# The routing's one-hot choice and its rank products placed behind four more score maxima

## What was changed

On VectorE the one-hot compare and its cast (lines 691 and 692) move from ahead of maxima 16 to 19 to behind them. On TensorE the two rank products move behind tiles 20 and 21 and shared products 24 and 25. VectorE's copy of the ranks moves from behind maximum 19 to behind maximum 21. The instructions themselves and their data are as before.

```diff
--- before.py
+++ after.py
@@ -688,17 +688,19 @@
             v_out(5)
             negmax_cut(0, 0)
             negmax_turn(0)
-            route(nc.vector.tensor_tensor(onehot, pick2, pickmax.unsqueeze(2).to_broadcast([P, NT, E]), ALU.is_equal))
-            nc.vector.tensor_copy(onehot_bf, onehot.rearrange("p t e -> p (t e)")).then_inc(onehot_ready, 1)
             for n in range(16, 18):
                 row_max(n, 1, n % 16)
             v_out(6)
             v_out(7)
             for n in range(18, 20):
                 row_max(n, 1, n % 16)
+            route(nc.vector.tensor_tensor(onehot, pick2, pickmax.unsqueeze(2).to_broadcast([P, NT, E]), ALU.is_equal))
+            nc.vector.tensor_copy(onehot_bf, onehot.rearrange("p t e -> p (t e)")).then_inc(onehot_ready, 1)
+            for n in range(20, 22):
+                row_max(n, 1, n % 16)
             dve.wait_ge(rank_psum, 1)
             nc.vector.tensor_copy(ranks.rearrange("p a t e -> p (a t e)"), ps[:, 7, 0:2 * NT * E]).then_inc(ranks_ready, 1)
-            for n in range(20, AHEAD):
+            for n in range(22, AHEAD):
                 row_max(n, 1, n % 16)
 
 
@@ -1186,15 +1188,15 @@
             pe.wait_ge(v_ready, 16)
             sgu_product(22)
             sgu_product(23)
+            max_pair(20)
+            sgu_product(24)
+            sgu_product(25)
             pe.wait_ge(onehot_ready, 1)
             pe.wait_ge(casts_ready, 1)
             pe.wait_ge(ones_ready, 2)
             pe.wait_ge(v_ready, 12)
             pe.matmul(ps[:, 7, 0:NT * E], before_bf[:, :], onehot_bf, start=True, stop=True)
             pe.matmul(ps[:, 7, NT * E:2 * NT * E], ones_bf[:, :], onehot_bf, start=True, stop=True).then_inc(rank_psum, 1)
-            max_pair(20)
-            sgu_product(24)
-            sgu_product(25)
             max_pair(22)
             sgu_product(26)
             sgu_product(27)
```

## What the kernel has to compute

```python
xn = _layernorm(x, axis=-1)                                  # x: 1024 tokens x 256
x = x + attn(xn) + ffn(xn)
# attn: q and k from a latent of 64, each half rotated; 16 heads of 16
scores = jnp.einsum('bhqd,bhkd->bhqk', q, k) / math.sqrt(HD)
out = jnp.einsum('bhqk,bhkd->bhqd', jax.nn.softmax(scores, axis=-1), v)
# ffn: 8 experts, TOP_K = 1, besides one shared expert
logits = x @ router_w.T
top_vals, top_idx = jax.lax.top_k(logits, TOP_K)
scores = sigmoid(top_vals at top_idx, -inf elsewhere)
routed = sum over e of (up * silu(gate)) @ down_proj[e], (gate, up) = (x * scores[:, e]) @ gate_up_proj[e]
shared = (silu(x @ shared_gate_w) * (x @ shared_up_w)) @ shared_down_w
```

## The kernel as it stood

| what | value |
| --- | --- |
| time, median of 3 runs | 343.86 us (343.85 to 345.53) |
| the profiled execution's own time | 344.85 us |
| its span in the profile | 343.1 us |
| TensorE matmul busy | 327.9 us (96%) |
| VectorE busy | 253.6 us (74%) |
| ScalarE busy | 219.0 us (64%) |
| GpSimd busy | 147.9 us (43%) |

### Profiler output for the unedited kernel

The page is one execution under the profiler, slowest core; times in us unless marked ns, Lnnn a source line. Parts: engine busy times, 40 slices in busy tenths (PEclk is TensorE's granted clock), DMA queues, the critical chain, the costliest instruction groups (busy, mean ns, idle before and its releaser), DMA issues.

```text
span 343.1 us, 6129 instructions
## 1 busy us (share of the span) xinstructions
PE 327.9 (96%) x2016; PEld 179.1 (52%) x2017; DVE 253.6 (74%) x311; ACT 219.0 (64%) x385; POOL 147.9 (43%) x144
## 2 busy tenths in 40 slices
PE   6899997998999999999999999999989999999994
PEld 2464564443333333433333333334878888888883
DVE  6457489688899999999999997193785756657123
ACT  1384213145888888888888889996665675666200
POOL 6208974143976030060603004143788844534062
PEclk9999999699999999999999999999999999999999
DMA  7843908349082196400013000744111111111044
GB/s 215 272 129 120 183 1 262 91 126 184 3 231 79 45 418 276 188 2 2 2 34 153 3 1 3 304 173 127 41 46 48 46 46 61 46 46 47 15 111 150
DMA packets 19590, 37.14 MB, mean 108 GB/s; under 512 B 4420, under 2 KB 11972, under 8 KB 18404
## 3 DMA queue, kind: packets, MB, share of 16 engines
q1 hardware_dynamic: 15312, 30.03, 27.6%
q0 software_dynamic: 1264, 4.06, 3.9%
q10 hardware_dynamic: 2992, 2.75, 2.6%
HBM read 26.39 MB, written 10.22 MB: 107 GB/s over the span
## 4 chain that ended last, share of the span: by engine, by line
PE 77%; DVE 9%; issue 6%; POOL 3%; DMA 2%; ACT 1%; POOLq 0%; ACTq 0%; DVEq 0%
PE ps L1214 21%; PE ps L1222 20%; PE ps L1058 7%; PE ps L1121 5%; PE ps L1324 5%; DVE negmax L646 4%; PE ps L1309 3%; PE ps L1306 3%; PE ps L1311 3%; POOL work L1020 2%; PE ps L1318 2%; DMA work<-sorted_y,dest_i 1%; PE ps L1100 1%; PE ps L1276 1%; PE ps L1045 1%
## 5 line engine op out<-in xcount | busy, mean ns | idle before, releaser
L646 DVE TENSOR_REDUCE negmax<-ps 128x1 f32<-128x1024 f32 x128 | 152.9, 1220 | 20.7 <-PE ps L1121 20.2
L522 ACT ACTIVATE probs<-ps 128x512 f32<-128x512 f32 x172 | 92.0, 601 | 13.6 <-PE ps L1214 10.1
L1121 PE MATMUL ps<-stacks 48*128 48x512 f32 x256 | 86.5, 452 | 4.1 <-DVE negmax L646 4.1
L1214 PE MATMUL ps<-stacks 50*128 50x512 f32 x256 | 88.7, 448 | 0.1
L1214 PEld LDWEIGHTS ps<-stacks 50*128 50x128 f32 x256 | 38.1, 184 | 58.9 <-ACT probs L522 35.2
L1222 PE MATMUL ps<-probs,v_ones 128*32 128x256 f32 (+1 forms) x568 | 51.8, 436 | 0.0
L522 ACT ACTIVATE resid<-ps 128x512 f32<-128x512 f32 x84 | 45.6, 603 | 7.7 <-PE ps L1214 6.6
L995 POOL TENSOR_TENSOR staged<-arena,staged 128x1024 fp32r<-128x1024 f32 x15 | 35.6, 2373 | 31.2 <-ACT staged L550 31.2
L1121 PEld LDWEIGHTS ps<-stacks 48*128 48x128 f32 x256 | 35.6, 188 | 16.4 <-DVE negmax L646 12.9
L550 ACT CAST staged<-arena 128x1024 fp32r x30 | 31.2, 1044 | 12.5 <-PE ps L1311 12.4
L1058 PE MATMUL ps<-work 128*128 128x512 f32 x64 | 35.1, 668 | 0.9 <-ACT probs L511 0.9
(11 more groups left out here) (146 smaller groups left out, 399.8 us busy)
## 6 DMA issues: line engine op xcount, KB each, us to landing
arena<-gate_up SPq DMA_DIRECT2D x8, 1024.0 KB, 6.7
arena<-down SPq DMA_DIRECT2D x8, 512.0 KB, 7.9
parts_k<-parts SPq DMA_DIRECT2D x8, 256.0 KB
parts_q<-parts SPq DMA_DIRECT2D x8, 256.0 KB
sorted_x<-den POOLq DMA_DIRECT2D x1, 1920.0 KB, 8.4
tile_x<-sorted_x SPq DMA_DIRECT2D x15, 128.0 KB, 2.0
sorted_y<-probs ACTq DMA_DIRECT2D x15, 128.0 KB, 1.7
stacks<-parts_k SPq DMA_DIRECT2D x6, 256.0 KB, 4.3
```

Source lines behind the costliest of these rows:

```text
L522: nc.scalar.activation(probs_of[step % 3][:, j, :], ps[:, ring_bank(e), :], ACT.Exp, scale=HD ** -0.5).then_inc(ring_read, 1)
L646: nc.vector.tensor_reduce(negmax[:, c, side, 4 * jj + qt:4 * jj + qt + 1], ps[:, 2 + 2 * (i % 2):4 + 2 * (i % 2), :], AX.XY, ALU.max, nega ...
L1121: last = pe.matmul(ps[:, 2 + 2 * (n % 2) + kh, :], q_stack[rows, g, c, jj, qt * P:(qt + 1) * P], k_stack[rows, g, jj, kh * HALF:(kh + 1) * ...
L1214: pe.matmul(ps[:, ring_bank(e), :], k_stack[rows, g, j % SLOTS, kt * P:(kt + 1) * P], q_stack[rows, g, c, j % SLOTS, :], start=True, stop= ...
```

## Expected

The prediction took VectorE and TensorE handing each other banks to bound the changed stretch, and TensorE the later stages. Terms -2.27 - 1.90 + 0.8 = -3.4 us took 343.86 to 340.5 us, range 338.5 to 342.8.

## Measured

The edit saved 1.1% of the run time.

| | before | after |
| --- | --- | --- |
| median | 344.3 us (343.85 to 345.53) | 340.6 us (340.37 to 341.51) |
| the profiled execution's own time | 344.85 us | 340.39 us |
| its span | 343.1 us | 338.6 us |
| TensorE matmul busy | 327.9 us | 325.0 us |
| mean granted TensorE clock of the profiled execution | 0.99 | 0.997 |

The ratio of the times is 0.9889, with a 95% interval of 0.9851 to 0.9926: the kernel became about 1.1% faster.

A forecast was written before the change was run, and what follows sets the result against it.

The forecast's parts named there:

- the two instructions leave the path, 2.27 us: Ahead of maximum 16 on VectorE: with compare and cast moved away, it follows the transposition at once, saving about 2.27 us.
- the clock stays up, 1.90 us: On TensorE after the wait: if the clock stays up, shared products 22 and 23 return to 1.9 us, saving another 1.9 us.
- TensorE still waits 1.1 us ahead of tile 18: On TensorE, the idle time of 2.21 us for maximum 16 was to shrink to about 1.1 us.
- the routing comes back for 0.8 us, between 0.4 and 2.27 us: Between maxima 19 and 20 on VectorE: compare and cast cost 0.4 us with GpSimd quiet, up to 2.27; 0.8 assumed.
- VectorE's wait of 1.90 us for the rank products is the same path and adds nothing: On VectorE: the 1.90 us wait should vanish, but is the same path seen from the other engine, not added again.
- the lead lasts to the end: In the stages behind, paced by TensorE (busy 96% of the span): the 3.4 us lead should last, giving 340.5 us.
- The rival, that the routing meets GpSimd again and the low clock falls on four shared products: Routing costs 2.27 us, TensorE idles before pair 22, four products slow: 1.9 us lost, 345.8 us; chance of slower 0.06.

## Looking back

### Why the prediction was right

The main cause of the gain: two routing instructions on VectorE, 64 elements wide, ran beside GpSimd's subtractions and took 1.11 and 1.16 us instead of about 0.2 us each, right in front of maximum 16, for which TensorE waited 2.21 us ahead of score tile 18; and TensorE's clock fell to half at the end of that wait. The change moved the instructions to a time when they do not meet GpSimd and do not delay TensorE. From the end of the transposition ahead of maximum 16 (line 662) to the start of maximum 24 the kernel before took 16.46 us and the kernel after 11.82 us; below this is called the stretch. The prediction was 340.5 us, and the measured time is 340.6 us, against 344.3 us before.

- **Step: the two instructions leave the path, 2.27 us.** Right. When added products kept TensorE busy in its wait, so that the clock stayed up and the two instructions stayed long, the stretch took 14.10 us; the change takes another 2.28 us off it. What made them long was shown by leaving them at the old place and letting GpSimd begin its subtractions only behind them: they then took 0.18 and 0.20 us and the kernel 341.51 us, against 344.85 us for the kernel before beside it. In the trace of before each of them ends just behind one of GpSimd's two subtractions: the compare ran from 56.87 to 57.98 us and the cast from 58.01 to 59.17 us, while the subtractions ran from 56.63 to 57.89 and from 57.86 to 59.11 us. The Trainium skill, page "SBUF — State Buffer", section "Who interferes with whom", says that a VectorE instruction with two inputs in SBUF, or one in a two-port mode, contends with a GpSimd instruction that reads SBUF for a shared port pair, and that the later one is blocked until the other has finished. The trace agrees: the compare took 1.11 us beside a subtraction and 0.18 us without. The Trainium skill says in the same section that a reduction on trn2 never contends. The trace agrees as far as it goes: after the change two maxima, which read PSUM, ran beside the same subtractions and took 2.31 us, where others took 2.34 to 2.36 us.
- **Step: the clock stays up, 1.90 us.** Right in kind, a little small. With the order of before and ten added products to keep TensorE busy in its wait, tile 18 started as late as before, the clock did not fall, the stretch was 2.36 us shorter, and the kernel took 342.22 us against 344.85 us beside it. The prediction counted only shared products 22 and 23, which it put back at 1.9 us (they went from 3.80 to 2.11 us, so 1.69 us); the tile ahead of them gained as well, its last three products going from 1.22 to 0.73 us. This part was stated with an "if", and it was half of the gain in the profiled executions.
- **Step: TensorE still waits 1.1 us ahead of tile 18.** Too long, and it does not follow from the prediction's own terms, since 2.27 us taken off a wait of 2.21 us leave nothing. The wait ahead of the tile's first product is gone; 0.63 us is left ahead of its second. The figure is not in the sum.
- **Step: the routing comes back for 0.8 us, between 0.4 and 2.27 us.** Mis-sized, the largest error of the sum. It took 0.42 us and cost nothing, since VectorE had to wait another 0.23 us for TensorE's next tile. The prediction had VectorE set the pace there; TensorE did. It did not meet GpSimd either, whose next work began at 63.10 us, 0.2 us behind the cast, because that work waits for the same shared products.
- **Step: VectorE's wait of 1.90 us for the rank products is the same path and adds nothing.** Right. With the rank products moved but the choice left in its old place, VectorE waited 1.92 us for the next tile instead, and the kernel took 344.65 us, as before. With the choice moved and the rank products left in their old place, it took 341.99 us.
- **Step: the lead lasts to the end.** Right: the score product that started at 84.72 us started at 80.36 us after the change, 4.36 us earlier, and the first cast of the expert stage, at 231.31 us after, came 4.35 us earlier.
- **The sum.** The terms gave 3.4 us; the stretch gained 4.64 us and the profiled spans differ by 4.5 us. Two terms were off the same way: the clock gave 2.36 us and not 1.90, and the routing's return cost nothing and not 0.8 us. That the medians differ by 3.7 us, close to the forecast, is partly luck; so is the match of 340.5 with 340.6 us, since the forecast started from 343.86 us and the median before turned out at 344.3 us. Executions of the kernel before lie between 343.64 and 346.9 us and those with a higher mean granted clock are the shorter ones (343.64 to 344.02 us at 0.992 and above, 346.32 to 346.9 us at 0.985 and below); the low clock also comes at other places of the front, and its length around this wait differs (about 6.8 us in the profiled execution of before, about 3.4 us in that of the kernel with the rank products moved alone, whose stretch took 15.36 us). How much of it a median execution loses in this one wait was not settled.
- **The rival, that the routing meets GpSimd again and the low clock falls on four shared products.** It did not come: the clock read 1.00 all through the stretch.

### What to carry to other kernels

A small VectorE instruction that takes about six times its usual length, as these two did, is a sign to look at what GpSimd runs at the same time. Either of the two can be moved: letting GpSimd start 0.69 us later, with VectorE's order as it was, brought the kernel to 341.51 us, nearly the gain of the change. A wait of TensorE can cost twice, by itself and by the clock behind it, so price both, from the rows of the products that follow the wait; the second price varied here from one execution to another. When two engines hand buffers to each other, a wait on one is often the other's delay seen again, and only one of them may be added up.

### What the runs showed of the hardware

- The cast has one input in SBUF, and it too was held until the end of a GpSimd subtraction: 1.16 us beside it, 0.20 us alone.
- The same loss stands in every one of these kernels at the split of the maxima (line 656): 1.28 us beside GpSimd's product of the shared halves (55.66 to 56.93 us in the kernel after), and 0.18 us for the same instruction at 83.82 us. It lies ahead of maximum 16, and no run here removed it.
- TensorE's clock fell late. In the trace of before TensorE stood idle from 58.14 to 60.35 us; the granted clock read 1.00 until about 60.2 us and 0.50 from there to 67 us. Behind a wait of the same 2.21 us, in the kernel with the rank products moved alone, it read 1.00 until about 64.9 us, 3 us after the products had begun again, and then 0.50 until 68.2 us. The price is paid by the work behind the wait.
- Shorter waits did not always leave the clock up. In the kernel after it read 1.00 past waits of 0.63 and 0.85 us; with the choice moved and the rank products left, it fell to 0.50 at about 71.8 us, after waits of 0.63, 0.52 and 0.82 us.
- Ten bf16 products of 512 columns took 2.32 us in the long wait, the clock read 1.00 behind them, and five of seven executions took 342.11 to 342.62 us against a median of 344.85 us without them.
